# V reload tiles in other buffers with waits per token block, the last score round one V block later, and attention steps moved within the Wo projection

## The chip, the cores and the metric

The kernel runs on the 8 NeuronCores of one Trainium2 chip. Each core does the same work on its own 1024 tokens of 8192; nothing is exchanged between cores. The metric is the device time in microseconds of the slowest core.

## The reference

One adaLN transformer layer on x of shape 8192 x 2048, cut to what matters here:

```python
h = layernorm(x) * (1 + ca) + sa
q, k, v = h @ Wq.T, h @ Wk.T, h @ Wv.T          # 2048 x 2048 each
# per token: 32 x 32 scores over heads (two halves of 16), softmax over heads
att = softmax(q k^T * SCALE)                    # per token
out = (att[:16, :16] - lam * att[16:, 16:]) @ v # 16 x 128 per token
out = out * rsqrt(mean(out * out)) * (1 - LAM_INIT)
x = x + ga * (out @ Wo.T + bo)
h = layernorm(x) * (1 + cb) + sb
x = x + gb * ffn(h)                             # ternary weights, 8-bit activations, Hadamard transform
```

The attention is among the heads of one token, so a token's attention needs all 2048 columns of its own V row and nothing of other tokens.

## The kernel before, in words

Everything is written out by hand: each engine has its own program (`sp_prog`, `pool_prog`, `act_prog`, `pe_prog`, `dve_prog`), an engine runs its program in order, and semaphores connect them. On the SBUF side one large tensor `AR` is cut by `arena(kb, cols)` into homes given in KB per partition.

**Weights.** All float32 weight tiles (1 MB each) come over SP's queue into a ring of four slots, in the fixed order `ring_order`: "G" and "W" tiles are used by the attention half, "M" tiles (`mean`, ACT, line 906) are the feed-forward weights, read once only for the mean of their magnitudes. A slot is loaded again when its tile was used, so an ACT that waits also stops the loads. Each W tile is split by ACT (`w_hi`, line 901) and DVE (`w_lo`, line 1670) into two bf16 tiles.

**V.** TensorE computes V in 64 half blocks (`v_block(vb)`, line 1345, 48 matmuls each); a V block `b = vb // 2` is 256 columns (`c`) by 256 tokens (`tp`), and `VBLK` gives the order: c = 0 to 5 with tp 0 to 3 each, then (6,0) (6,1) (7,0) (7,1) (6,2) (6,3) (7,2) (7,3). So all columns of the token block tp = 0 are there after b = 26, of tp = 1 after b = 27, of tp = 2 after b = 30, of tp = 3 after b = 31. ACT copies each block out of PSUM (`v_evict`, line 945) and stores it to the DRAM tensor `vscr` over its own queue (`v_spill`, line 923); the stores of block b add 16 to `vs_done[b % 3]`.

**Scores.** In four rounds of eight parts the per-token scores are computed between V half blocks: round i runs a part after each of the half blocks S0[i] to S0[i] + 7 (`scores`, line 1371). Each round reads q and k from `Q2` (64 to 80 KB) and `K2` (80 to 96 KB), which POOL's queue fills for the round (`qk_load`, line 783) once the previous round is done. DVE and ACT do the softmax (`sm_front`, `sm_exp`, `sm_back`) and leave the transposed weights in `DT`; the last piece adds to `dt_done`.

**Attention steps.** 32 steps `av(j)` (line 1391, 4 matmuls of 128 x 128) multiply a block-diagonal matrix built by DVE (`bd`, line 1769) with a V tile of 64 tokens, `vgr(u)`, u = j // 2. POOL's queue loads that tile from `vscr` (`vg_load(u)`, line 798, 512 KB in rows of 512 bytes). Steps 0 to 15 stand in the last six V half blocks (from vb = 58, every 16 matmuls), steps 16 to 31 in Wo's tiles by the tables `AV_WO` and `AV_AT`. After a step, ACT and DVE normalise it (`av_slot`), TensorE transposes it two steps later (`tr`, line 1402), and ACT and DVE write the bf16 pairs `AHI`, `ALO` (`a_hi` line 1006, `a_lo` line 1778).

**Wo.** 32 tiles of 48 matmuls (line 1459); tile u needs `w_hi`/`w_lo` of its weights, and the bias step `wo_bias(u-2)` (ACT, line 1062) to have freed its bank. Tiles 0 to 15 use the attention output of the first half, so they need steps 0 to 15; tiles 16 to 31 need all. DVE adds the residual (`x2_make`, line 1828), for which POOL's queue loads rows of x (`xp_load`, line 806) into homes that V's steps leave: `xp_load(12, 16)` goes to 192 to 200 KB, `xp_load(0, 3)` to 96 to 102 KB, where `vev`, the source of the V stores, lies. All four must have landed before `x2_make(0)`.

**POOL's queue** in this stretch is one list in program order: `qk_load(0..3)`, `vg_load(0..2)`, a wait for `dt_done` 16, `xp_load(3, 8)`, `xp_load(12, 16)`, `vg_load(3..8)`, `xp_load(0, 3)`, `vg_load(9)`, `xp_load(8, 12)`, `vg_load(10)`, then the stores of x2 mixed with `vg_load(11..15)`. Its waits are:

```python
if u == 0:
    g.wait_ge(score_done, 8)
    for d in range(3):
        g.wait_ge(vs_done[d], 16 * (10 if d < 1 else 9))   # 28 V blocks stored
elif u == 8:
    for d in range(3):
        g.wait_ge(vs_done[d], 16 * (11 if d < 2 else 10))  # all 32
if u >= 3:
    g.wait_ge(av_done, 2 * (u - 3) + 2)
```

Of the kernel before, what the change touches and what calls it, by code (L numbers as in the profile page):

```python
# [45 lines left out]
def build_program():  # L46
# [51 lines left out]
    def sem(name):  # L98
        return nc.semaphore(name).__enter__()
# [3 lines left out]
    def arena(kb, cols):  # L103
        return AR[:, int(kb * KB):int(kb * KB) + cols]
# [64 lines left out]
        return arena(64 + 4 * (u % 2), 1024)  # L169

    def vgr(u):
        return arena(72 + 4 * (u % 3), 1024)

    def outs(j):
        return arena(84 + 2 * (j % 4), 512)
# [127 lines left out]
    vs_done = [sem(f"vs_done{i}") for i in range(3)]  # L303
# [77 lines left out]
    def unit_id(n):  # L381
        if n < NA:
            return n, 0
        if n < NAB:
            return LEAD + (n - NA) // 2, (n - NA) % 2
        return NB + n - NAB, 1
# [47 lines left out]
    for n in range(NA, NAB):  # L434
        k, h = unit_id(n)
# [39 lines left out]
        return arena(128 + 8 * (pos[("F", t)] % NRING), 1024).bitcast(I16)  # L475


    S0 = (5, 19, 33, 47)
    SMB = {}
    for i in range(4):  # L480
        SMB[(S0[i] + 5) // 2] = (i, 0)
        SMB[(S0[i] + 9) // 2] = (i, 1)

# [26 lines left out]
    AV_WO = {}  # L510
    AV_AT = {}
    for u in range(32):
        AV_AT[u] = []
        for k in (0, 24):
            if (1, 24) <= (u, k) and len(AV_WO) < 16 and (u % 2 == 0 or k == 24 * (u == 1)):
                AV_AT[u].append(NAVIN + len(AV_WO))
                AV_WO[u, k] = AV_AT[u][-1]
    TR_TAIL = {}
# [186 lines left out]
    def pool_prog(g):  # L705
# [81 lines left out]

        def vg_load(u):
            if u == 0:
                g.wait_ge(score_done, 8)  # L790
                for d in range(3):
                    g.wait_ge(vs_done[d], 16 * (10 if d < 1 else 9))
            elif u == 8:
                for d in range(3):
                    g.wait_ge(vs_done[d], 16 * (11 if d < 2 else 10))
            if u >= 3:
                g.wait_ge(av_done, 2 * (u - 3) + 2)
            g.dma_start(
                out=vgr(u).rearrange("p (g e) -> p g e", e=128),
                in_=vscr.rearrange("t (j e) -> (t j) e", e=128)[  # L800
                    u * 1024:(u + 1) * 1024, :].rearrange("(g p) e -> p g e", p=128)
            ).then_inc(vg_ld[u % 3], 16)

        def xp_load(f0, f1):
            kb = 96 + 2 * f0 if f0 < 8 else 184 + 2 * (f0 - 8)
            g.dma_start(
                out=arena(kb, 512 * (f1 - f0)).rearrange("p (f t) -> p f t", t=512),
                in_=xT[f0 * 128:f1 * 128, 0:512].rearrange("(f p) t -> p f t", p=128)
            ).then_inc(xp_ld, 16)
# [3 lines left out]
        for u in range(3):  # L813
            vg_load(u)
        g.wait_ge(dt_done, 16)
        xp_load(3, 8)
        xp_load(12, 16)
        for u in range(3, 9):
            vg_load(u)
        xp_load(0, 3)  # L820
        vg_load(9)
        g.wait_ge(v_done, 32)
        xp_load(8, 12)
        vg_load(10)
        un = 11
        for u in range(32):
            while un < 16 and 2 * (un - 3) + 1 in [j for w in range(u + 1) for j in AV_AT[w]]:
# [371 lines left out]
    def pe_prog(t):  # L1199
# [206 lines left out]
        for vb in range(64):  # L1406
# [3 lines left out]
            for i in range(4):  # L1410
                if S0[i] <= vb < S0[i] + 8:
                    scores(i, vb - S0[i])

# [841 lines left out]
    with nc.Block() as blk:  # L2255
        @blk.sync
        def _(q):
            sp_prog(q)

        @blk.gpsimd  # L2260
        def _(g):
            pool_prog(g)

        @blk.scalar
        def _(s):
            act_prog(s)

        @blk.tensor
        def _(t):
            pe_prog(t)  # L2270

        @blk.vector
        def _(v):
            dve_prog(v)
# [62 lines left out]
```

## Time and profile before

| what | value |
|---|---|
| median of 3 runs | 3122.53 us (3116.73 to 3131.20) |
| the profiled execution, its own time | 3148.34 us |
| its span, slowest core (core 5) | 3146.8 us |
| spans of cores 0 to 7 | 3118.3, 3094.3, 3112.8, 3099.3, 3132.5, 3146.8, 3095.4, 3111.4 us |
| mean granted TensorE clock of cores 0 to 7 | 0.974, 0.981, 0.977, 0.980, 0.968, 0.966, 0.981, 0.978 |
| busy on core 5: TensorE, DVE, ACT, POOL | 95%, 57%, 45%, 6% of the span |
| moved by DMA | 850.78 MB, mean 270 GB/s |

The profile is of one execution, and all its rows are of core 5 unless another core is named. Times in rows are us from the start of the span. V runs from about 830 to 1254 us, Wo from 1254 to 1625 us, and the feed-forward half to the end. A row of the timeline is a run of like instructions: its start, its length, and in brackets how long the engine sat idle before it and what released it.

### The profile page before, as it was taken

What the parts mean: (1) busy time and instruction counts of PE and PEld (TensorE: products, weight loads), DVE (VectorE), ACT (ScalarE), POOL (GpSimd) and SP (SyncE); (2) the same over time, 40 slices, a digit from 0 to 9 for tenths busy, and PEclk for the clock granted to TensorE, in tenths of its full rate; (3) what the DMA queues carried; (4) which work ended last, traced back from release to release, by engine and by line L of the source; (5) the groups of instructions that cost most, each with busy time, mean ns of one, the idle gap of its engine ahead of it and who ended that gap; (6) DMA issues with size and microseconds to landing.
All of it is one profiled execution on the core that took longest, in us unless ns stands there. A gap on an engine that the chain in (4) does not pass through costs nothing.

```text
span 3146.8 us, 49666 instructions; the slowest of 8 cores (3094.3 to 3146.8 us)
## 1 busy us (share of the span) xinstructions
PE 3004.1 (95%) x19204; PEld 1743.4 (55%) x19204; DVE 1793.9 (57%) x1863; ACT 1401.5 (45%) x1583; POOL 183.3 (6%) x260
## 2 busy tenths in 40 slices
PE   6899999999999999999997999999999987989999
PEld 1344444444688888454443444444444434878888
DVE  4553323213233235455667887687687698988741
ACT  4343333313455457676857566665666421110100
POOL 0000000000000001100011020011010000000000
PEclk8999998899999999999999999999999998989999
DMA  9999989949999997889987898799989665676754
GB/s 297 309 303 300 318 290 290 305 143 324 286 294 280 284 301 229 293 312 309 319 290 245 287 307 279 253 286 314 290 267 322 230 217 165 231 245 216 267 178 140
DMA packets 177255, 850.78 MB, mean 270 GB/s; under 512 B 16512, under 2 KB 57472, under 8 KB 95488
## 3 DMA queue, kind: packets, MB, share of 16 engines
q1 hardware_dynamic: 97552, 680.06, 66.9%
q0 software_dynamic: 28672, 113.26, 10.7%
q10 hardware_dynamic: 50800, 54.27, 5.8%
q8 instruction: 157, 2.57, 0.3%
q14 instruction: 74, 0.61, 0.1%
HBM read 746.87 MB, written 100.66 MB: 269 GB/s over the span
## 4 chain that ended last, share of the span: by engine, by line
PE 66%; DMA 15%; DVE 7%; DVEq 4%; ACT 3%; issue 3%; ACTq 1%; SPq 1%; POOL 0%; another core or an unknown queue 0%; POOLq 0%
PE PS L1516 22%; PE PS L1265 17%; PE PS L1573 7%; PE PS L1345 7%; PE PS L1459 6%; DMA AR<-wmP 3%; DMA AR<-qscr 2%; DMA AR<-wP 2%; DMA AR<-wgP 2%; DMA AR<-wuP 1%; PE PS L1371 1%; DMA AR<-uscr 1%; PE PS L1279 1%; ACT AR L1095 1%; DVEq L2197 1%
## 5 line engine op out<-in xcount | busy, mean ns | idle before, releaser
L1516 PE MATMUL PS<-AR 128*128 128x512 bf16 x4096 | 914.2, 382 | 0.0
L1516 PEld LDWEIGHTS PS<-AR 128*128 128x128 bf16 (+1 forms) x4096 | 395.5, 99 | 503.7 <-issue 54.8
L1265 PE MATMUL PS<-AR 128*128 128x512 bf16 x2784 | 638.4, 395 | 3.0 <-ACT AR L935 3.0
L906 ACT ACTIVATE AR<-AR 128x2048 f32<-128x2048 f32 x192 | 375.7, 1958 | 309.2 <-DMA AR<-wgP 170.3
L1573 PE MATMUL PS<-AR 128*128 128x256 bf16 x4096 | 461.5, 277 | 28.9 <-DVE AR L2115 17.8
L1265 PEld LDWEIGHTS PS<-AR 128*128 128x128 bf16 x2784 | 281.2, 101 | 359.0 <-issue 108.6
L1573 PEld LDWEIGHTS PS<-AR 128*128 128x128 fp8e4 x4096 | 405.6, 99 | 84.3 <-issue 32.9
L1095 ACT ACTIVATE AR<-AR,ppt 128x2048 int16<-128x2048 f32 x192 | 376.8, 1990 | 51.3 <-DMA AR<-wgP 25.1
L1670 DVE TENSOR_TENSOR AR<-AR 128x2048 bf16<-128x2048 f32 x80 | 184.4, 2305 | 370.0 <-ACT AR L901 370.0
L1345 PE MATMUL PS<-AR 128*128 128x256 bf16 x3072 | 347.1, 274 | 0.0
L1459 PE MATMUL PS<-AR 128*128 128x512 bf16 x1536 | 339.2, 382 | 3.8 <-ACT AR L1062 3.8
L1345 PEld LDWEIGHTS PS<-AR 128*128 128x128 bf16 x3072 | 299.4, 98 | 37.2
L1628 DVE SCALAR_TENSOR_TENSOR AR<-AR,CST 128x2048 f32<-128x2048 f32 x60 | 141.1, 2352 | 224.5 <-DMA AR<-wmP 223.7
L1459 PEld LDWEIGHTS PS<-AR 128*128 128x128 bf16 x1536 | 150.9, 98 | 183.8 <-issue 10.1
L1193 ACT ACTIVATE AR<-AR 128x4096 f32<-128x4096 f32 x16 | 57.9, 3619 | 321.1 <-DVE AR L2039 317.2
L901 ACT ACTIVATE AR<-AR 128x2048 bf16<-128x2048 f32 x80 | 154.3, 1928 | 104.3 <-DMA AR<-wP 95.7
L1151 ACT ACTIVATE AR<-AR 128x512 f32<-128x512 f32 x128 | 80.6, 630 | 258.5 <-DVE AR L2178 258.4
L2158 DVE TENSOR_TENSOR AR<-AR,PS 128x512 f32<-128x512 f32 x128 | 87.4, 683 | 59.6 <-PE PS L1516 54.8
L2178 DVE TENSOR_TENSOR AR<-PS,AR 128x512 f32<-128x512 f32 x128 | 88.0, 688 | 49.6 <-PE PS L1485 44.8
L935 ACT ACTIVATE AR<-PS 128x512 f32<-128x512 f32 x64 | 37.3, 588 | 150.5 <-PE PS L1265 97.4
L1828 DVE SCALAR_TENSOR_TENSOR AR<-AR,mvec 128x512 f32<-128x512 f32 x32 | 24.0, 751 | 124.6 <-ACT AR L1062 103.1
L2196 DVE TENSOR_TENSOR AR<-PS,AR 128x256 f32<-128x256 f32 x64 | 26.9, 420 | 114.9 <-PE PS L1573 114.9
(194 smaller groups left out, 2532.2 us busy)
## 6 DMA issues: line engine op xcount, KB each, us to landing
AR<-wgP SPq DMA_DIRECT2D x128, 1024.0 KB, 10.5
AR<-wuP SPq DMA_DIRECT2D x128, 1024.0 KB, 10.8
AR<-wdP SPq DMA_DIRECT2D x128, 1024.0 KB, 9.9
AR<-wmP SPq DMA_DIRECT2D x96, 1024.0 KB, 11.0
AR<-wP SPq DMA_DIRECT2D x80, 1024.0 KB, 11.3
AR<-tD SPq DMA_DIRECT2D x64, 1024.0 KB, 6.2
AR<-uscr ACTq DMA_DIRECT2D x12, 2048.0 KB, 23.9
tD<-AR POOLq DMA_DIRECT2D x64, 256.0 KB, 9.0
```

The source lines that it names most:

```text
L901: s_.activation(whi(w), ring_slot("W", w), AF.Copy).then_inc(whi_done, 1)
L906: s_.activation(sl, sl, AF.Abs, accum_out=redp[:, m:m + 1]).then_inc(mean_done, 1)
L1095: s_.activation(stage16(t), ring_slot("F", t), AF.Identity, scale=ppt[:, col:col + 1]).then_inc(conv_done, 1)
L1265: mm = t.matmul(bank, wt[:, ci * 128:(ci + 1) * 128], HH[:, half, q, ci, :], start=(k == 0), stop=(k == 47))
L1345: mm = t.matmul(vbank(b)[:, (tb % 2) * 256:(tb % 2) * 256 + 256], HH[:, tb // 4, q, ci, (tb % 4) * 128:(tb % 4) * 128 + 128], wt[:, (ci % ...
L1459: mm = t.matmul(pbk[u % 2], wt[:, ci * 128:(ci + 1) * 128], mv[:, ci * 512:(ci + 1) * 512], start=(k == 0), stop=(k == 47))
L1516: mm = t.matmul(bank[:, :], w[:, ci * 128:(ci + 1) * 128], H2Q[h][:, ci * 512:(ci + 1) * 512], start=(ci == 0), stop=(ci == 15))
L1573: mm = t.matmul(pbk[i % 4][:, 0:256], w[:, kk * 128:(kk + 1) * 128], zpart(qi, g, c)[:, x * 256:(x + 1) * 256], start=(c == 0 and g == 0 a ...
L1628: v.scalar_tensor_tensor(acc, w, cfm[:, ci:ci + 1], acc, op0=ALU.mult, op1=ALU.add).then_inc(gemv_done, 1)
L1670: v.tensor_tensor(wlo(w), ring_slot("W", w), whi(w), op=ALU.subtract).then_inc(wlo_done, 1)
L2158: v.tensor_tensor(gt(m), gt(m), ubank[m % 2][:, :], op=ALU.mult).then_inc(prod_done, 1)
L2178: v.tensor_tensor(gt(n), gbank[n % 2][:, :], GS[:, h * 512:(h + 1) * 512], op=ALU.mult).then_inc(scale_done, 1)
```

## The change

It does four things.

1. `vgr(0)` and `vgr(1)` get homes at 192 and 196 KB; the other tiles stay at 72, 76 and 80 KB by u % 3. Those three overlap `Q2` and `K2`, the two new homes don't.
2. The waits of `vg_load` are per token block: u = 0 waits for 27 stored V blocks and no longer for the scores; u = 2 waits for the last scores; u = 4 for 28 blocks; u = 8 for 31. The wait for all 32 moves behind `vg_load(10)`, in front of `xp_load(0, 3)`. In POOL's list `xp_load(12, 16)` moves behind `vg_load(4)`, since it overwrites the homes of tiles 0 and 1, and `vg_load(9)` and `vg_load(10)` move in front of `xp_load(0, 3)` and of the wait for the last V block.
3. The last score round starts one half block later (S0[3] is 48, not 47).
4. In Wo, step 16 stands at the start of tile 2 where it stood in the middle of tile 1; the 16 steps follow the same pattern (two in even tiles, one in odd ones) up to tile 12, so each comes one place later, and the last two transposes stand in tiles 13 and 14, not 12 and 13.

```diff
     def vgr(u):
-        return arena(72 + 4 * (u % 3), 1024)
+        return arena(192 + 4 * u if u < 2 else 72 + 4 * (u % 3), 1024)
...
-    S0 = (5, 19, 33, 47)
+    S0 = (5, 19, 33, 48)
...
-            if (1, 24) <= (u, k) and len(AV_WO) < 16 and (u % 2 == 0 or k == 24 * (u == 1)):
+            if u >= 2 and len(AV_WO) < 16 and (u % 2 == 0 or k == 0):
...
         def vg_load(u):
             if u == 0:
+                for d in range(3):
+                    g.wait_ge(vs_done[d], 16 * 9)
+            elif u == 2:
                 g.wait_ge(score_done, 8)
+            elif u == 4:
                 for d in range(3):
                     g.wait_ge(vs_done[d], 16 * (10 if d < 1 else 9))
             elif u == 8:
                 for d in range(3):
-                    g.wait_ge(vs_done[d], 16 * (11 if d < 2 else 10))
+                    g.wait_ge(vs_done[d], 16 * (11 if d < 1 else 10))
...
         xp_load(3, 8)
-        xp_load(12, 16)
         for u in range(3, 9):
             vg_load(u)
+            if u == 4:
+                xp_load(12, 16)
+        vg_load(9)
+        vg_load(10)
+        for d in range(3):
+            g.wait_ge(vs_done[d], 16 * (11 if d < 2 else 10))
         xp_load(0, 3)
-        vg_load(9)
         g.wait_ge(v_done, 32)
         xp_load(8, 12)
-        vg_load(10)
```

The kernel's lines after `vg_load` move down by up to 7 (line 1391 becomes 1398, 1459 becomes 1466). How the instructions stand:

On POOL, from the last q loads to the first store of x2 (L798 is `vg_load`, L806 is `xp_load`), before:

```order
L783 DMA AR<-qscr 64x4096 x2
L798 DMA AR<-vscr 128x8x128 [waits score_done,vs_done0,vs_done1,vs_done2]
L798 DMA AR<-vscr 128x8x128 x2
L806 DMA AR<-xT 128x5x512 [waits dt_done]
L806 DMA AR<-xT 128x4x512
L798 DMA AR<-vscr 128x8x128 [waits av_done] x5
L798 DMA AR<-vscr 128x8x128 [waits vs_done0,vs_done1,vs_done2,av_done]
L806 DMA AR<-xT 128x3x512
L798 DMA AR<-vscr 128x8x128 [waits av_done]
L806 DMA AR<-xT 128x4x512 [waits v_done]
```

and now (L802 is `vg_load`, L810 is `xp_load`):

```order
L783 DMA AR<-qscr 64x4096 x2
L802 DMA AR<-vscr 128x8x128 [waits vs_done0,vs_done1,vs_done2]
L802 DMA AR<-vscr 128x8x128
L802 DMA AR<-vscr 128x8x128 [waits score_done]
L810 DMA AR<-xT 128x5x512 [waits dt_done]
L802 DMA AR<-vscr 128x8x128 [waits av_done]
L802 DMA AR<-vscr 128x8x128 [waits vs_done0,vs_done1,vs_done2,av_done]
L810 DMA AR<-xT 128x4x512
L802 DMA AR<-vscr 128x8x128 [waits av_done] x3
L802 DMA AR<-vscr 128x8x128 [waits vs_done0,vs_done1,vs_done2,av_done]
L802 DMA AR<-vscr 128x8x128 [waits av_done] x2
```

The first two V tiles stand ahead of the wait for the scores, one x load went two V tiles back, and the last two V tiles of this list went ahead of the other x loads.

On TensorE, where the last score round begins (L1345 is V, L1371 the scores), before:

```order
L1345 MATMUL PS<-AR 128x256 [waits vev_done]
L1345 MATMUL PS<-AR 128x256 x95
L1371 MATMUL PS<-AR 32x32 [waits qk_ld0,qk_ld1,qk_ld2,qk_ld3,smsub_done]
L1371 MATMUL PS<-AR 32x32 x31
L1345 MATMUL PS<-AR 128x256 [waits wlo_done,whi_done,vev_done]
L1345 MATMUL PS<-AR 128x256 x47
```

and now (V is L1352, the scores are L1378):

```order
L1352 MATMUL PS<-AR 128x256 [waits vev_done]
L1352 MATMUL PS<-AR 128x256 x95
L1352 MATMUL PS<-AR 128x256 [waits wlo_done,whi_done,vev_done]
L1352 MATMUL PS<-AR 128x256 x47
L1378 MATMUL PS<-AR 32x32 [waits qk_ld0,qk_ld1,qk_ld2,qk_ld3,smsub_done]
L1378 MATMUL PS<-AR 32x32 x31
```

One half block of V, 48 matmuls, came ahead of the round's first part and its wait for q and k.

On TensorE at the start of Wo (L1459 is Wo, L1391 a step, L1402 a transpose), before:

```order
L1459 MATMUL PS<-AR 128x512 x72
L1391 MATMUL PS<-AR 128x128 x4
L1459 MATMUL PS<-AR 128x512 x24
L1391 MATMUL PS<-AR 128x128 x4
L1459 MATMUL PS<-AR 128x512 x24
L1391 MATMUL PS<-AR 128x128 x4
L1402 MATMUL PS<-CST,AR 128x128 x4
```

and now (L1466, L1398 and L1409):

```order
L1466 MATMUL PS<-AR 128x512 x96
L1398 MATMUL PS<-AR 128x128 x4
L1466 MATMUL PS<-AR 128x512 x24
L1398 MATMUL PS<-AR 128x128 x4
L1466 MATMUL PS<-AR 128x512 x24
L1398 MATMUL PS<-AR 128x128 x4
L1409 MATMUL PS<-CST,AR 128x128 x4
```

Step 16 has 96 Wo matmuls ahead of it, not 72.

## Rows read from the trace of the kernel before

**Rows 1.** Part 1 of the page: TensorE's share of the span.
```profile
PE 3004.1 (95%) x19204; PEld 1743.4 (55%) x19204; DVE 1793.9 (57%) x1863; ACT 1401.5 (45%) x1583; POOL 183.3 (6%) x260
```

**Rows 2.** Groups of TensorE by line: form, busy and mean ns, idle before, releaser.
```profile
L1459 PE MATMUL PS<-AR 128*128 128x512 bf16 x1536 | 339.2, 382 | 3.8 <-ACT AR L1062 3.8
...
L1371 PE MATMUL PS<-AR 64*32 64x32 f32 x2048 | 47.1, 293 | 4.0 <-DMA AR<-qscr 3.2 <-DMA AR<-kscr 0.8
...
L1391 PE MATMUL PS<-AR 128*128 128x128 f32 x256 | 35.8, 285 | 9.2 <-DMA AR<-vscr 9.2
```

**Rows 3.** Timeline of TensorE, last score round to Wo: start, length, work, idle before.
```profile
1127.04 1.46 PE L1371 MATMUL PS<-AR 64*32 64x32 f32 x64 [2.18 <-DMA AR<-qscr]
1128.43 5.41 PE L1345 MATMUL PS<-AR 128*128 128x256 bf16 x48
...
1167.53 1.47 PE L1371 MATMUL PS<-AR 64*32 64x32 f32 x64
...
1175.70 15.89 PE L1345 MATMUL PS<-AR 128*128 128x256 bf16 x144
1196.81 2.04 PE L1391 MATMUL PS<-AR 128*128 128x128 f32 x8 [5.22 <-DMA AR<-vscr]
...
1254.48 15.70 PE L1459 MATMUL PS<-AR 128*128 128x512 bf16 x72
1274.19 2.05 PE L1391 MATMUL PS<-AR 128*128 128x128 f32 x8 [4.02 <-DMA AR<-vscr]
...
1296.88 10.52 PE L1459 MATMUL PS<-AR 128*128 128x512 bf16 x48
```

**Rows 4.** Timeline of POOL's DMA issues: start, length, work, idle before.
```profile
1184.98 2.69 POOL L798 DMA_DIRECT2D AR<-vscr  x3 [94.34 <-DMA vscr<-AR]
1190.42 1.65 POOL L806 DMA_DIRECT2D AR<-xT  x2 [2.75 <-DVE AR L1761]
...
1262.34 0.88 POOL L798 DMA_DIRECT2D AR<-vscr  x1 [34.02 <-DMA vscr<-AR]
```

**Rows 5.** Chain of waits in order of time: start, length, what.
```profile
1090.12 36.67 DMA AR<-qscr
...
1181.94 2.38 DMA vscr<-AR
...
1184.98 11.49 DMA AR<-vscr
```

**Rows 6.** Windows: PE, PEld, DVE, ACT, POOL busy, PEclk, DMA share, GB/s.
```profile
1160.00:1170.00 10.00, 10.00 (x194) 8.80 (x193) 5.15 (x10) 5.45 (x6) 0.00 (x0) 1.00 1.00 360
...
1178.00:1187.00 9.00, 9.00 (x85) 8.06 (x83) 6.44 (x11) 5.19 (x6) 2.02 (x3) 1.00 0.20 74
...
1196.80:1201.60 4.80, 4.79 (x25) 4.00 (x26) 0.00 (x0) 2.58 (x10) 0.00 (x0) 0.55 1.03 330
...
1274.00:1284.00 10.00, 9.81 (x41) 5.71 (x42) 2.09 (x3) 2.78 (x11) 0.57 (x1) 0.72 0.76 258
```

**Rows 7.** DMA issues of POOL and ACT: form, KB, us from issue to landing.
```profile
AR<-xT POOLq DMA_DIRECT2D x1, 1024.0 KB, 20.2
...
vscr<-AR ACTq DMA_DIRECT2D x1, 256.0 KB, 5.7
...
vscr<-AR ACTq DMA_DIRECT2D x1, 256.0 KB, 12.9
```

**Rows 8.** Timelines of ACT and DVE: start, length, work, idle before.
```profile
1169.04 0.37 ACTq L923 DMA_DIRECT2D vscr<-AR  x1
...
1281.82 0.75 DVE L1828 SCALAR_TENSOR_TENSOR AR<-AR,mvec 128x512 f32<-128x512 f32 x1 [21.57 <-DMA AR<-xT]
...
1418.82 0.69 ACT L1062 ACTIVATE AR<-PS,CST 128x512 f32<-128x512 f32 x1 [5.35 <-PE PS L1459]
```

**Rows 9.** Waits of TensorE on cores 4 and 7, 820 to 1500 us: total, times, longest.
```profile
PE PS L1391 <- DMA AR<-vscr: 4.2, 3, 2.8
...
PE PS L1391 <- DMA AR<-vscr: 9.9, 2, 6.6
```

## The prediction, on record before the changed kernel ran

> **What bounds the kernel now.** I read the page first: TensorE is busy for 95% of the span [rows 1], so its idle time, some 143 us of 3146.8, is what a change of waits can win. The groups of TensorE by line come next; of all this idle time only 9.2 us lie before the attention steps (for V tiles read back from DRAM) and 4.0 us before the scores (for q and k) [rows 2]. The change touches nothing else. TensorE's timeline then shows where they lie: 2.18 us at 1127.04 before the first part of the last score round, 5.22 us at 1196.81 before step 0 and 4.02 us at 1274.19 before step 16 [rows 3]. Other losses, at the start, in the first feed-forward units and at the end, stay as they are.
>
> **What the two reload waits cost.** A wait also costs what comes after it. From 1196.8 on the granted clock is 0.55 for 4.8 us, and from 1274 on 0.72 for 10 us, with TensorE busy for nearly all of both windows [rows 6]; before the two waits it was 1.00, and what it did before the clock fell was wait. Against full clock that is 4.8 x 0.45 = 2.2 us and 10 x 0.28 = 2.8 us. So step 0 costs 5.2 + 2.2 = 7.4 us and step 16 costs 4.0 + 2.8 = 6.8 us.
>
> **Part 1: the first two V tiles, earlier.** Before, POOL issues the tiles at 1184.98 [rows 4], after the store of the 28th block was issued at 1181.94 and landed 2.38 us later; the first tile lands after 11.49 us, at 1196.5 [rows 5]. It is due when V's last free stretch ends, 1175.70 + 15.89 = 1191.6 [rows 3]. Now it waits for the 27th block, whose store ACT issued at 1169.04 [rows 8], right after the half block that ended at 1167.5, where the next score part began [rows 3]. In the new order that half block ends one score part earlier (1.4 us) and without the wait of 2.18 us, at 1163.9, so the store goes out at 1165.4; it may be held to some 1168 by the two M tiles ahead of it on ACT, as DMA is full there (share 1.00) [rows 6]. Stores issued in this stretch took 5.7 us, or 12.9 us under the fullest load [rows 7], so the store has landed at 1171 to 1181; I take 1174. The reload is then issued about 10.5 us earlier than before. With the same 11.5 us it lands at 1186, while step 0 is now due at 1191.6 - 2.2 = 1189.4. I expect no wait, with 3 us in hand, more because DMA has a hole (share 0.20 from 1178 to 1187 [rows 6]) into which the load now falls. The worst ends, a store at 1181 and 11.5 us, give 1192.5, a wait of 3.1 us in place of 5.2. Gain 7.4 us, ends 2 and 7.4.
>
> The Trainium skill's page "DMA: Bandwidth & Descriptors" (section "Anatomy of one DMA — SWDGE (gpsimd) path") puts a POOL transfer at about 2.0 us plus bytes over 436 GB/s, by which I estimate 3.2 us for this 512 KB tile; then it would have been there at 1188.2, step 0 would never have waited, and this term would be 0. The row's 11.49 us and the wait of 5.22 us say otherwise, so the sum goes by the row.
>
> **What is queued behind the new waits.** Tile 2 now waits for the last score part. That part ends at 1181.0 - 2.2 + 1.5 - 1.4 = 1178.9: the half block ahead of it takes 5.4 us and one part 1.4 us [rows 3]. Tile 2 is due at step 4, about 11.5 us after step 0 (steps come every 3 us), at 1201: cover 22 us. The softmax of the last piece now starts 3 to 4 us later against the clock; before, the x load that waits for its end went out at 1190.42 [rows 4], so it goes out near 1191 to 1194. Tile 3 stands behind it and waits for step 1 anyway (1193). It is due at step 6, 1207, and has one x load of 1.25 MB ahead of it where there were two of 2.25 MB; the longest x load took 20.2 us with both and two V tiles in the queue [rows 7]. I take half of that, landing at about 1203, and cost it at nothing; without that cover it is a wait of 1 to 4 us. DVE's block diagonal for step 0 needs the last score part and 5 us of DVE work, 1184 against 1189.4: hidden.
>
> **Part 2: the second reload, tile 8.** Before, it is issued at 1262.34 after the 32nd block's store [rows 4]. Now it waits for the 31st, which is done two half blocks and their steps earlier (5.4 us and three steps with their transposes of 1.3 us each, twice: an estimate of 18 us), and step 16 itself comes 24 matmuls later. Issue near 1237 and 11.5 us to land give 1249 against a due time after 96 Wo matmuls, 1247 + 21 = 1268. It is there by far: gain 6.8 us, and no other end worth a bound. Steps, transposes and their matmuls are the same number, so moving them costs nothing by itself.
>
> **Part 3: the score round.** The q and k loads are issued at 1088 to 1090 in both, and the last lands at 1126.8, 36.67 us after issue [rows 5]. The part is due at 1124.9 before and one half block, 5.4 us, later now [rows 3]: the 2.18 us go. The clock was not lost there. Gain 2.2 us.
>
> **Part 4: x rows, later in the queue.** `x2_make(0)` waited on DVE until 1281.82 for x loads that shared the queue with three V tiles [rows 8]. Now two x loads (1.75 MB) go out alone after the last store, near 1255 in new time, and land at about 1267 to 1275 (12 to 20 us; rows 7 has the 20.2). TensorE needs DVE's work behind them first at the transpose in front of Wo tile 3, near 1281, and that work is some 9 us: the deadline is 1272. Likely hidden or a little late; the cover is 5 us, and beyond it each us late is a us lost. I take 0, ends 0 and -3.
>
> **Does the gain survive Wo?** Per Wo tile of 10.5 us [rows 3] the ring wants 3 MB, so DMA nearly bounds it. But ACT waits 5.35 us for TensorE in one tile at 1418.82 [rows 8]: there ACT and the ring are ahead, and an earlier TensorE is followed. I take the whole gain through.
>
> **Sum.** 7.4 + 6.8 + 2.2 = 16.4 us on core 5, so its profiled 3148.3 would be 3131.9. Other cores lose less: core 4 waits 4.2 us in all, core 7 9.9 us in two [rows 9]; with 2 to 3 us of clock for each long wait they win 7 to 15 us. The median run, 3122.5, is 0.8% under the profiled one, and which core ends it isn't known. I take 13 us: **3109.5 us**. A measurement of this kernel can tell about 0.5% (15.6 us) from no change, so this lies inside it.
>
> **Rivals.**
> - *The earlier transfers meet a full DMA.* The page "DMA: Bandwidth & Descriptors" of the Trainium skill (section "Issuing engines are not separate DMA queues") says that all queues run on the same 16 engines, so an earlier issue buys no bandwidth; DMA's share of 1.00 from 1160 to 1170 [rows 6] agrees. As a mechanism here: the store lands at 1181, step 0 still waits 3 us with 2 us of clock, x rows are 3 us late, and Wo takes back some. For it speaks the full stretch, against it the hole at 1178 and ACT's slack. Gain 2 to 7 us, 3118. Chance 0.17.
> - *It wins more.* ACT and the ring no longer stand still for steps 0 and 16 and for x rows, and the 3.8 us that Wo's tiles wait for ACT [rows 2] go too. Gain 16.4 + 3.8 = 20 us, 3102. Chance 0.11.
> - *Slower: x rows come too late.* They are now last in POOL's list, behind all V tiles and the last store. If they took the 36.67 us of the q load [rows 5], they would land at 1292, DVE would hold back the transposes by 20 us, plus 2.8 us of clock, and 16.4 - 22.8 leaves 6 us lost: 3129. It decides from a landing after 1272, and turns the sign from about 1286. Against it: these are long rows, and x loads took at most 20.2 us [rows 7]. With it I count a longer spell of lower clock in these runs. Chance 0.11.
> - *The change doesn't do what it says:* then step 0 or 16 still waits for V tiles; this is in the first rival.
>
> **How the numbers follow.** The forecast has 0.61, of which 0.14 lies past 15.6 us. Faster: 0.14 + 0.10 of the second rival = 0.24. Slower by over 15.6 us: 0.06 of the third. The rest, 0.70, is within 0.5%. The range 3097 to 3127 takes the forecast (3105 to 3117), the first rival, the second to its middle and the third up to 3127.
>
> **What would show it.** Right: no wait for V tiles before the steps, no wait for q before the last round, granted clock 1.00 from step 0 to Wo tile 3, and POOL's first V issue near 1174. Wrong: a wait before step 0, 6 or 16, or before the transpose in front of tile 3 released by DVE behind x rows; or TensorE's waits for ACT in Wo's second half (3.8 us now) grown by what was won.

## The result and the profile after

| | before | changed |
|---|---|---|
| time, median of all 22 runs of each (us) | 3130.76 | 3115.49 |
| ratio, 95% interval | | 0.9961 [0.9946, 0.9976] |
| span of the profiled execution, slowest core (us) | 3146.8 (core 5) | 3115.7 (core 1) |
| own time of that execution (us) | 3148.3 | 3117.26 |
| stage V to Wo, mean of 8 cores (us) | 790.2 | 782.7 |
| of it V / Wo (us) | 420.9 / 369.3 | 416.1 / 366.6 |

The change wins 12 us by the ratio (7 to 17 by its interval); the forecast was 13. In a second, slower state the cores of one die show a lower granted clock: the medians count executions in it, the ratios leave them out, and the stage times of e1 and e9 below, whose profiles show it, are not compared. The two spans should not be compared directly: on core 5 of before the matmuls of line 1265, far from the change, took 638.4 us, and on core 1 of the page after they take 607.7. So I use a stage: from the first V matmul to the start of the last Wo matmul, read for each core of one execution. The cores scatter by 4 to 6 us, so a mean of 8 is good to about 2 us and a difference of two means to about 3.

The page of the changed kernel, core 1: the share of TensorE and the group of Wo (columns as in [rows 1, 2]).

```profile
PE 2975.3 (95%) x19204; PEld 1736.3 (56%) x19204; DVE 1794.5 (58%) x1863; ACT 1405.0 (45%) x1583; POOL 183.2 (6%) x260
...
L1466 PE MATMUL PS<-AR 128*128 128x512 bf16 x1536 | 339.5, 382 | 6.0 <-ACT AR L1069 6.0
```

TensorE's timeline on core 5, the core of [rows 3]: start, length, work, idle before. The groups are the first and the last part of the last score round, the free stretch of V, step 0, the start of Wo, step 16 and the transpose ahead of tile 3.

```profile
1089.07 1.48 PE L1378 MATMUL PS<-AR 64*32 64x32 f32 x64
...
1136.33 1.53 PE L1378 MATMUL PS<-AR 64*32 64x32 f32 x64
1137.79 10.65 PE L1352 MATMUL PS<-AR 128*128 128x256 bf16 x96
1148.28 1.06 PE L1398 MATMUL PS<-AR 128*128 128x128 f32 x8
...
1203.80 20.88 PE L1466 MATMUL PS<-AR 128*128 128x512 bf16 x96
1224.52 1.05 PE L1398 MATMUL PS<-AR 128*128 128x128 f32 x8
...
1238.24 0.63 PE L1409 MATMUL PS<-CST,AR 128*128 128x128 f32 x4 [0.53 <-DVE AR L1798]
```

All three waits of [rows 3] are gone, and the step takes 1.06 us where it took 2.04: the clock no longer falls there. Core 5's stage went from 794.8 to 776.0 us, 18.8 us against the 16.4 forecast. On all eight cores the waits for V tiles fell from a mean of 6.4 us to one wait of 1.6 us, on core 0 (step 10).

Core 1, now the slowest, shows what the change costs. Its timeline of TensorE:

```profile
1158.35 1.06 PE L1398 MATMUL PS<-AR 128*128 128x128 f32 x8
...
1213.95 20.88 PE L1466 MATMUL PS<-AR 128*128 128x512 bf16 x96
...
1246.81 1.05 PE L1398 MATMUL PS<-AR 128*128 128x128 f32 x8
1253.44 1.09 PE L1409 MATMUL PS<-CST,AR 128*128 128x128 f32 x4 [5.58 <-DVE AR L1798]
1254.32 12.98 PE L1466 MATMUL PS<-AR 128*128 128x512 bf16 x48
```

Its windows around that wait (columns as in [rows 6]):

```profile
1240.00:1247.80 7.80, 7.80 (x45) 4.57 (x42) 3.71 (x4) 4.82 (x6) 0.56 (x1) 1.00 0.10 40
1247.80:1253.40 5.60, 0.07 (x1) 0.00 (x0) 4.68 (x7) 5.46 (x22) 1.46 (x2) 0.92 0.95 307
1253.40:1258.00 4.60, 4.56 (x13) 2.21 (x14) 3.78 (x5) 3.89 (x4) 0.55 (x1) 0.50 1.00 289
1258.00:1268.00 10.00, 10.00 (x48) 4.92 (x47) 4.27 (x5) 4.53 (x14) 0.00 (x0) 0.94 0.99 325
```

Its timeline of DVE:

```profile
1242.13 0.75 DVE L1835 SCALAR_TENSOR_TENSOR AR<-AR,mvec 128x512 f32<-128x512 f32 x1 [22.41 <-DMA AR<-xT]
1242.97 0.43 DVE L1841 COPY AR<-AR 128x512 f32<-128x512 f32 x1
1243.32 2.29 DVE L1677 TENSOR_TENSOR AR<-AR 128x2048 bf16<-128x2048 f32 x1
...
1248.14 0.75 DVE L1835 SCALAR_TENSOR_TENSOR AR<-AR,mvec 128x512 f32<-128x512 f32 x1 [2.20 <-ACT AR L1069]
...
1249.87 2.29 DVE L1677 TENSOR_TENSOR AR<-AR 128x2048 bf16<-128x2048 f32 x1 [0.20 <-ACT AR L908]
...
1252.40 0.69 DVE L1798 TENSOR_TENSOR AR<-PS,rmst 128x512 f32<-128x512 f32 x1
```

And its chain of waits in order of time:

```profile
1214.89 12.85 DMA vscr<-AR
...
1229.12 12.92 DMA AR<-xT
```

Read from the bottom: the last V store takes 12.85 us, only then does POOL issue the last x rows, and they land 12.92 us later, 28.1 us after Wo began. `x2_make(0)` waits for them on DVE. The product of step 16 (line 1798) stands behind it, a second `x2_make` that waits 2.20 us for ACT, and two halves of weight tiles (line 1677), 10.3 us in all. The transpose ahead of tile 3 waits 5.58 us, and the clock after it is 0.50 for 4.6 us and 0.94 for 10 us: another 2.3 + 0.6 us. DMA is nearly idle (share 0.10) just before, since what would free the weight ring, DVE's line 1677 and ACT's M tiles, stands behind the same wait: SP issues no weight load from 1226.06 to 1245.68. Core 1's stage grew from 789.0 to 793.0 us. By core, 0 to 7, this wait is 2.4, 5.6, 2.3, 1.7, 0, 0.5, 0.2 and 0 us; none is seen before.

### The profile page after: what moved, and what is told of

It is laid out like the page before. It is cut to its first block, busy times and chain, and to the rows that moved or that the text cites. A ratio compares the mean times of both kernels' runs of the same rounds, so it can differ in the third digit from the quotient of the medians.

```text
span 3115.7 us, 49672 instructions; the slowest of 8 cores (3087.3 to 3115.7 us)
## 1 busy us (share of the span) xinstructions
PE 2975.3 (95%) x19204; PEld 1736.3 (56%) x19204; DVE 1794.5 (58%) x1863; ACT 1405.0 (45%) x1583; POOL 183.2 (6%) x260
## 4 chain that ended last, share of the span: by engine, by line
PE 69%; DMA 13%; DVE 7%; DVEq 4%; ACT 3%; issue 2%; ACTq 0%; another core or an unknown queue 0%; POOL 0%; SPq 0%; POOLq 0%
PE PS L1523 21%; PE PS L1272 19%; PE PS L1352 8%; PE PS L1580 7%; PE PS L1466 6%; DMA AR<-wP 3%; DMA AR<-wuP 2%; DMA AR<-uscr 2%; DMA AR<-wgP 1%; PE PS L1286 1%; DVEq L2204 1%; PE PS L1378 1%; DMA AR<-wmP 1%; DMA AR<-xT 1%; DMA AR<-qscr 1%
## 5 line engine op out<-in xcount | busy, mean ns | idle before, releaser
L1523 PE MATMUL PS<-AR 128*128 128x512 bf16 x4096 | 917.3, 383 | 0.0
L1272 PE MATMUL PS<-AR 128*128 128x512 bf16 x2784 | 607.7, 382 | 0.0
L1102 ACT ACTIVATE AR<-AR,ppt 128x2048 int16<-128x2048 f32 x192 | 377.3, 1992 | 57.7 <-DMA AR<-wgP 25.3
L1352 PE MATMUL PS<-AR 128*128 128x256 bf16 x3072 | 347.3, 274 | 0.7 <-DVE AR L1677 0.7
L1466 PE MATMUL PS<-AR 128*128 128x512 bf16 x1536 | 339.5, 382 | 6.0 <-ACT AR L1069 6.0
L1352 PEld LDWEIGHTS PS<-AR 128*128 128x128 bf16 x3072 | 299.7, 98 | 37.9 <-issue 0.7
L1466 PEld LDWEIGHTS PS<-AR 128*128 128x128 bf16 x1536 | 151.1, 99 | 186.7 <-issue 13.2
L1963 DVE TENSOR_SCALAR AR<-AR 128x2048 bf16<-128x2048 int16 x96 | 66.8, 696 | 48.8 <-ACT AR L1102 47.4
```

The lines of the kernel that those rows point to most:

```text
L1102: s_.activation(stage16(t), ring_slot("F", t), AF.Identity, scale=ppt[:, col:col + 1]).then_inc(conv_done, 1)
L1272: mm = t.matmul(bank, wt[:, ci * 128:(ci + 1) * 128], HH[:, half, q, ci, :], start=(k == 0), stop=(k == 47))
L1352: mm = t.matmul(vbank(b)[:, (tb % 2) * 256:(tb % 2) * 256 + 256], HH[:, tb // 4, q, ci, (tb % 4) * 128:(tb % 4) * 128 + 128], wt[:, (ci % ...
L1466: mm = t.matmul(pbk[u % 2], wt[:, ci * 128:(ci + 1) * 128], mv[:, ci * 512:(ci + 1) * 512], start=(k == 0), stop=(k == 47))
L1523: mm = t.matmul(bank[:, :], w[:, ci * 128:(ci + 1) * 128], H2Q[h][:, ci * 512:(ci + 1) * 512], start=(ci == 0), stop=(ci == 15))
```

## The experiments

Columns: ratio to before (95% interval, where it was timed); stage mean and longest core; waits of TensorE, mean of eight cores, for V tiles, and ahead of the first Wo transpose (line 1798); then `x2_make(0)`'s start after Wo's start. Each row is the changed kernel with the one edit named, except where it says before.

| run | ratio | stage, longest | V tiles | first transpose | x2 after Wo |
|---|---|---|---|---|---|
| before | 1 | 790.2, 794.9 | 6.4 | 0 | 27.6 |
| changed | 0.9961 [0.9946, 0.9976] | 782.7, 793.0 | 0.2 | 1.6 | 24.0 |
| e1 before + steps' move | 1.0011 [0.9967, 1.0055] | not compared | 3.8 | 5.3 | 28.2 |
| e2 steps undone | 0.9971 [0.9936, 1.0007] | 786.0, 795.0 | 0 | 0.2 | 23.7 |
| e3 scores undone | 1.0006 [0.9956, 1.0055] | 789.4, 799.7 | 0 | 3.5 | 26.1 |
| e4 homes undone | 0.9932 [0.9878, 0.9986] | 784.1, 788.7 | 0 | 0.4 | 22.9 |
| e5 x loads swapped | 0.9962 [0.9933, 0.9990] | 783.6, 792.3 | 0 | 1.1 | 23.5 |
| e6 steps from tile 2, middle | 1.0002 [0.9958, 1.0046] | 781.7, 785.4 | 0 | 0 | 22.8 |
| e7 store earlier | 0.9992 [0.9944, 1.0040] | 782.7, 789.0 | 0 | 0.6 | 23.0 |
| e8 several together | 0.9981 [0.9920, 1.0041] | 782.7, 788.0 | 0.1 | 0 | 25.3 |
| e9 tile 0 waits for 28 blocks | | not compared | 0.2 | 0.5 | 23.1 |
| e10 reload part alone | | 790.2, 797.4 | 0 | 1.4 | 25.3 |
| e11 x rows loaded twice | | 791.9, 798.2 | 0 | 7.9 | 30.5 |
| e12 e5 and e6 together | 0.9965 [0.9954, 0.9977] | 783.8, 794.5 | 0 | 0 | 23.6 |

Every timed interval overlaps that of the changed kernel, so the times don't order the variants, and what follows rests on waits and stage times. The two do not always go together: e6, e7 and e8 are as short in the stage as the changed kernel, but the interval of each one's ratio contains 1.

**e1, the steps' move alone**, on the kernel before:

```diff
-            if (1, 24) <= (u, k) and len(AV_WO) < 16 and (u % 2 == 0 or k == 24 * (u == 1)):
+            if u >= 2 and len(AV_WO) < 16 and (u % 2 == 0 or k == 0):
```

> Kernel before with the steps' table of the change alone (step 16 at the start of Wo tile 2). Theory (each wait is its own and worth its length plus the clock after it): the wait of 3 to 4 us before step 16 goes on all cores, since the reload that landed some 20 us after Wo's start now has 21 us; the wait before step 0 stays as before (0 to 6.6 us by core). But x rows are then late for the transpose ahead of Wo tile 3, since x loads still stand behind a V tile: a new wait there, released by DVE, of 5 to 12 us, more than in the changed kernel. Time: 0 to 6 us slower than the changed kernel would need for the other parts, about 3 us faster to 4 us slower than before. Rival (the transposes don't hang on x rows): no wait at the transpose, and 6 us faster than before.

Step 16's wait went on seven cores (core 7 still waits 3.1 us there), step 0's stayed on six (0.7 to 5.7 us), and the wait at the first transpose came on all eight, 2.8 to 7.2 us. Core 3's POOL issues, then its TensorE at step 0:

```profile
1158.64 2.69 POOL L798 DMA_DIRECT2D AR<-vscr  x3 [92.05 <-DMA vscr<-AR]
1164.12 1.65 POOL L806 DMA_DIRECT2D AR<-xT  x2 [2.79 <-DVE AR L1761]
```

```profile
1170.96 2.04 PE L1391 MATMUL PS<-AR 128*128 128x128 f32 x8 [5.68 <-DMA AR<-vscr]
```

The transpose's wait is not due to later x rows: `x2_make(0)` starts at 28.2 us, as before (27.6). Its deadline moved. On core 5 of the kernel before, DVE makes step 16's product with one weight half between it and `x2_make(0)`, 3.7 us after the latter's start at 1281.82 [rows 8], and the first transpose stands at 1289.94, which is 35.5 us after Wo's start at 1254.48 [rows 3]. DVE, then TensorE:

```profile
1283.00 2.29 DVE L1670 TENSOR_TENSOR AR<-AR 128x2048 bf16<-128x2048 f32 x1
...
1285.52 0.69 DVE L1791 TENSOR_TENSOR AR<-PS,rmst 128x512 f32<-128x512 f32 x1
```

```profile
1289.94 0.60 PE L1402 MATMUL PS<-CST,AR 128*128 128x128 f32 x4
```

With the product's 0.7 us, `x2_make(0)` had until 35.5 - 4.4 = 31 us after Wo's start. But 6.8 of the 35.5 us are step 16's own wait and clock: once that is gone, 24.3 us are left. In the changed kernel the transpose is due 33.9 us after Wo's start (core 5: 1237.71 against 1203.80), and the product, a place later, comes 10.3 + 0.7 us after `x2_make(0)` starts (core 1 above): 22.9 us. The step's wait for its V tile had been the cover of the x rows, and the move of the steps takes another 1.4 us from it.

**e2, the steps' move undone:**

```diff
-            if u >= 2 and len(AV_WO) < 16 and (u % 2 == 0 or k == 0):
+            if (1, 24) <= (u, k) and len(AV_WO) < 16 and (u % 2 == 0 or k == 24 * (u == 1)):
```

> Changed kernel with the steps' table of before (step 16 in the middle of Wo tile 1). Theory: V tile 8 waits only for 31 blocks and is there at step 16, so no wait for V tiles; the first transpose in Wo stands earlier, in the middle of tile 2, about 7 us before its place in the changed kernel, so it waits 7 to 13 us for DVE, which is behind x rows: slower than the changed kernel by about 6 us. Rival (the steps' move is what took the wait before step 16 away): a wait for V tiles of 3 to 4 us at step 16 comes back.

No core waits for a V tile: the wait for 31 blocks is enough for step 16. The first transpose waits 1.6 us on core 5 and at most 0.2 us elsewhere, not the 7 to 13 us that were expected. Transposes further on wait up to 6.7 us for DVE's other product (line 1785). The stage is 3.3 us longer than the changed kernel's, which is within what a difference of two means can show.

**e3, the score round back:**

```diff
-    S0 = (5, 19, 33, 48)
+    S0 = (5, 19, 33, 47)
```

> Changed kernel with the last score round one half block earlier again (S0 47). Theory as predicted: only the wait for q ahead of the round comes back, 0 to 2 us by core, and nothing else: 1 us slower than the changed kernel, no difference that can be measured. Rival (after the result: the 27th block's store lands late, so it is the round's move, which leaves a part of 1.4 us between the last store and step 0, that hides the reload): waits for V tiles before step 0 of 1 to 4 us come back on some cores, and 2 to 4 us are lost.

On core 0 the wait for q is back ahead of the last round:

```profile
1098.12 1.49 PE L1378 MATMUL PS<-AR 64*32 64x32 f32 x64 [2.64 <-DMA AR<-qscr]
```

No core waits for a V tile. The stage is 789.4 us, 6.7 longer than with the move, and only 0.8 us under that of before. Of the 6.7 some 5 are seen as waits. The waits before scores are 4.7 us on the mean for 1.6; of these 3 us more, 1.4 stand before the last round, and the rest before earlier rounds, which the edit doesn't touch. The first transpose's is 3.5 for 1.6, since `x2_make(0)` starts 2.1 us later after Wo's start: the last V store lands later, 11.6 us after Wo's start on the mean for 9.3. Why it does is open.

**e4, the homes back**, and tile 0 waits for the scores again:

```diff
-        return arena(192 + 4 * u if u < 2 else 72 + 4 * (u % 3), 1024)
+        return arena(72 + 4 * (u % 3), 1024)
...
+                g.wait_ge(score_done, 8)
```

> Changed kernel with all V tiles in their old three homes, so that tile 0 waits again for the last score part as well as for 27 stored blocks; everything else as changed. Theory as predicted (the early issue of tiles 0 and 1 is what removes the wait): issue moves to 1.5 us after the last half block with scores, 0 to 9 us later by core, and a wait of 2 to 5 us before step 0 comes back on most cores with 2 us of clock: 4 to 6 us slower. Rival (in the changed kernel POOL still issued tile 0 within 2 us of the scores' end on 5 of 8 cores, because the 27th store landed late; so the homes buy little): no wait or under 1 us before step 0, time the same as the changed kernel's.

No core waits for a V tile, and the stage and the ratio are no worse. Tile 0 is issued 9.5 us before step 0 on the mean, for 12.3 in the changed kernel. The other homes buy nothing that these runs can show.

**e5, the two last x loads swapped:** rows 8 to 11 ahead of the wait for the last store, rows 0 to 2 last.

```diff
+        g.wait_ge(v_done, 32)
+        xp_load(8, 12)
         for d in range(3):
             g.wait_ge(vs_done[d], 16 * (11 if d < 2 else 10))
         xp_load(0, 3)
-        g.wait_ge(v_done, 32)
-        xp_load(8, 12)
```

> Changed kernel with the last two x loads swapped in POOL's list: rows 8 to 11, which need only V to be done, now go ahead of the wait for the last V store, rows 0 to 2 behind it. Theory (the first transpose in Wo waits for DVE, which waits for x rows that land last): 1 MB less stands behind the last store, so x2_make(0) starts 3 to 6 us earlier against Wo's start, and the wait released by DVE's outs step (0.5 to 5.6 us on five cores of the changed kernel) is under 1 us on all. Time 2 to 4 us less than the changed kernel's. Rival (the last store's own landing sets it): x2_make(0) moves by under 2 us and the wait stays.

`x2_make(0)` starts 0.5 us earlier on the mean; the first transpose still waits 4.0 us on core 2 and 3.2 us on core 4. On core 2 the chain's last V store and last x load, here and then in the changed kernel:

```profile
1222.15 16.64 DMA vscr<-AR
...
1239.39 8.28 DMA AR<-xT
```

```profile
1220.36 9.29 DMA vscr<-AR
...
1231.02 13.13 DMA AR<-xT
```

The load behind the store got faster and the store slower. The 1 MB load now goes out just ahead of the store, and the two land together, on every core within 0.9 us of each other. The store lands 13.2 us after Wo's start on the mean, for 9.3 in the changed kernel, and this takes back what the smaller load behind it wins.

**e6, the steps half a tile later still:**

```diff
-            if u >= 2 and len(AV_WO) < 16 and (u % 2 == 0 or k == 0):
+            if (2, 24) <= (u, k) and len(AV_WO) < 16 and (u % 2 == 0 or k == 0):
```

> Changed kernel with steps 16 and 17 one place later still (16 in the middle of Wo tile 2, 17 at tile 3), so that the first transpose stands ahead of tile 4, not 3. Theory (its deadline is what x rows miss): 12 us more, no wait released by DVE's outs step on any core; the waits released by a_lo (2 to 4 us on four cores), which come with late W tiles, stay. Time 2 to 4 us less than the changed kernel's. Rival (DVE is held by late W tiles, not by x rows): a wait of the same length comes back at the later transpose.

The first transpose waits on no core. Its stage is the shortest of all, by less than the error (781.7, longest core 785.4), and its ratio is not better.

**e7, the stores of V blocks 25 and 26 (counted from 0) ahead of ACT's M tiles**, as those behind them already are:

```diff
-            if b >= 28:
+            if b >= 26:
...
-            if 1 <= b < 28:
+            if 1 <= b < 26:
```

> Changed kernel with ACT's V stores of blocks 25 and 26 issued right after their copy, ahead of the two M tiles of that round. Theory (the 27th store goes out 1 to 4 us after its copy because ACT first waits for an M tile from the ring, and then lands late in a full DMA): the store is issued within 1 us of the copy; POOL issues V tile 0 earlier by 2 to 4 us on cores 0, 1, 2, 7-like (where it came at the scores' end or later). No wait before step 0 in either kernel, so the time is the same as the changed kernel's within 1 us. Rival (the landing alone is late): V tile 0's issue does not move.

From POOL's issue of tile 0 to step 0 there are now 16.1 us on the mean, for 12.3 in the changed kernel: the M tiles and the store's own flight held the reload back, as on core 1, where it was issued at 1150.38, 13.7 us after the 27th store and 8.0 us before step 0. The stage is the same (782.7): nothing was waiting for it.

**e8, the edits of e5, e6 and e7 together**, with `xp_load(12, 16)` behind `vg_load(7)` and two M tiles moved from Wo into V:

```diff
-    VB_MEANS = [2] * 32
+    VB_MEANS = [2 + 2 * (b == 27) for b in range(32)]
...
-    WO_MEANS = [(2 if u < 2 else 3 - 2 * (u % 2 == 0) if u < 17 else 2 if u < 25 else 1)
+    WO_MEANS = [(2 if u < 2 or u in (3, 5) else 3 - 2 * (u % 2 == 0) if u < 17 else 2 if u < 25 else 1)
...
-            if u == 4:
+            if u == 7:
                 xp_load(12, 16)
```

> Changed kernel with the swap of x loads, the steps one place later, the early stores, the x load of rows 12 to 15 moved from behind V tile 4 to behind V tile 7, and two M tiles moved from Wo tiles 3 and 5 into V block round 27, where ACT stood idle for 8 us and DMA's share was low. Theory: no wait for V tiles, none released by the outs step, and the a_lo waits in Wo tiles 3 to 5 (late W tiles) fall from a mean of 5.1 us per core to about 3, since the ring has 2 MB less to bring there. Time 5 to 8 us less than the changed kernel's, 0.6% under before. Rival (DMA is full over the whole stretch from V's end to Wo's end, so M tiles moved ahead only crowd out others): V's last rounds get longer by what Wo wins.

Wo is 1.9 us shorter and V 1.9 us longer; the sum stays. This is what the rival says, that what is taken out of Wo is paid in V, but both differences are within the error, and the run holds five edits at once: it isn't shown.

**e9, tile 0 waits for 28 blocks again**, as it did before the change:

```diff
-                    g.wait_ge(vs_done[d], 16 * 9)
+                    g.wait_ge(vs_done[d], 16 * (10 if d < 1 else 9))
```

> Changed kernel in which V tile 0 waits for 28 stored blocks, as before, not 27; homes, score round and steps as changed. Theory (each of homes, score round and block wait was seen or is now seen to be enough or not by itself; undoing the homes or the round alone brought no wait back): if the 27-block wait is what removes the wait before step 0, POOL issues tile 0 some 4 us after the last V half block before step 0's two (as before), step 0 is due 12 us after that half block (10.6 before), and with landings of 8 to 11 us a wait of 0 to 4 us comes back on most cores. Rival (the full DMA after the long wait was to blame, not the issue time): no wait on any core.

No core waits at step 0 (cores 3 and 5 wait 0.9 and 1.0 us at step 6), though the tile is issued 7.1 us before its step on the mean (6.6 on core 3). Core 3's POOL, then TensorE at step 0:

```profile
1157.62 2.69 POOL L802 DMA_DIRECT2D AR<-vscr  x3 [91.93 <-DMA vscr<-AR]
1166.18 0.88 POOL L810 DMA_DIRECT2D AR<-xT  x1 [5.87 <-DVE AR L1768]
```

```profile
1164.20 1.06 PE L1398 MATMUL PS<-AR 128*128 128x128 f32 x8
```

In e1 on core 3 the same tile, issued behind the same 28 blocks, landed 12.0 us after its issue; here it landed after 5.7, and on all eight cores after 4.8 to 6.2. In e1 it goes both ways: on cores 0 and 2 step 0 starts 7.1 and 7.0 us after the tile's issue, with a wait of at most 0.3 us. So the tile's own time is 5 to 7 us, and on about half of the cores of e1 something adds 4 to 5. What differs on the queue is that two x loads, 2.25 MB, follow the V tiles after 5.5 us in e1, before the tile has landed, and one of 1.25 MB after 8.6 us here, when it has. That is the score round's doing: the first x load waits for the end of the softmax (`dt_done`), which now comes half a V block later. The DMA issues of core 5, before and in the changed kernel, are in keeping with it (KB each, median us to landing):

```profile
AR<-vscr POOLq DMA_DIRECT2D x16, 512.0 KB, 12.5
```

```profile
AR<-vscr POOLq DMA_DIRECT2D x16, 512.0 KB, 8.2
```

So the tiles land faster, and that is enough without an earlier issue. That the x loads alone make the difference wasn't tried, and in e1 they follow after 5.5 us on the fast cores too.

The Trainium skill's page "DMA: Bandwidth & Descriptors" (section "Issuing engines are not separate DMA queues") says that all queues run on the same 16 engines; by that a load issued just behind another can take bandwidth from it. These rows and those of e5 agree with it, and do not prove it.

**e10, the reload's part alone** (scores and steps both undone).

> Kernel before with the homes, the waits per token block and POOL's new order alone; score round and steps as before. Theory (waits per block do it): no wait for V tiles before step 0 or step 16 on any core, or under 1 us; the first transpose in Wo (now in the middle of tile 2) waits for DVE 3 to 8 us; V and Wo together 785 to 788 us in the mean of the cores (790.2 before, 782.7 in the changed kernel). Rival (score round and steps are needed): V-tile waits of 2 to 4 us stay.

No core waits for a V tile, and the stage is 790.2 us, what it was before the change. The time came back as waits for q (up to 3.7 us) and as transposes that wait for line 1785, 6.4 to 6.5 us on cores 0, 3, 4 and 7. Here and in e3, the two runs with the changed queue and the old score round, the stage is 790.2 and 789.4 us. In the eight runs with the new round that can be compared (all but e9 and e11, whose loads are doubled) it lies between 781.7 and 786.0. So without this move next to nothing is won. Whether it would win as much alone wasn't tried.

**e11, x rows 8 to 11 loaded a second time**, after all x rows are there, with `x2_make(0)` waiting for it:

```diff
+        g.wait_ge(xp_ld, 64)
+        xp_load(8, 12)
...
-                v.wait_ge(xp_ld, 64)
+                v.wait_ge(xp_ld, 80)
```

> Changed kernel that loads x rows 8 to 11 a second time, after all x loads have landed, and lets x2_make(0) wait for it: 1 MB more behind the last V store. It measures what late x rows cost. Theory (the deadline of the transpose ahead of Wo tile 3, beyond which each us late is a us lost): x2_make(0) starts 6 to 12 us later against Wo's start, and the wait released by DVE's outs step grows on every core by about as much less what slack that core had: 6 to 14 us, with clock lost on all. Mean of V and Wo 790 to 795 us. Rival (other work hides it): waits grow by under half of that.

`x2_make(0)` starts 6.5 us later and the first transpose waits 6.3 us more, on the mean: past the deadline each us late is a us of wait. On core 2 the DVE row, then the TensorE row:

```profile
1253.54 0.75 DVE L1837 SCALAR_TENSOR_TENSOR AR<-AR,mvec 128x512 f32<-128x512 f32 x1 [27.09 <-DMA AR<-xT]
```

```profile
1264.85 1.09 PE L1411 MATMUL PS<-CST,AR 128*128 128x128 f32 x4 [10.25 <-DVE AR L1800]
```

The stage grew by 9.2 us, 2.9 more than the wait; that is no more than the error, but it is about what the clock costs behind a long wait on core 1 above. The deadline is 30.5 - 7.9 = 22.6 us after Wo's start; the changed kernel's cores fit it (a start at 21.9, 22.6 and 22.7 us: a wait of 0 to 0.2 us; at 23.1: 0.5; at 28.2: 5.6).

**e12, e5 and e6 together**, timed in five rounds.

> Changed kernel with both: x loads swapped and the steps one place later. Theory: no wait for V tiles and none released by the outs step on any core; a_lo waits of 2 to 5 us stay on some cores. Mean of V and Wo 780 to 782 us, against 782.7 in the changed kernel and 781.7 with late steps alone; ratio to the kernel before 0.994 to 0.996. Rival: no gain over the changed kernel, since late W tiles take what x rows gave.

No wait for V tiles or x rows is left on any core, and the time is that of the changed kernel, 0.9965 for 0.9961. The waits of transposes for line 1785 are 5.7 us on the mean, for 3.7 in the changed kernel. What took the place of the others is seen on core 7, ACT, DVE and TensorE in turn:

```profile
1275.27 1.91 ACT L913 ACTIVATE AR<-AR 128x2048 f32<-128x2048 f32 x1 [7.24 <-DMA AR<-wdP]
1277.09 0.19 ACT L913 ACTIVATION_READ_ACCUMULATOR AR<-AR 128x1 f32 x1
1277.18 0.67 ACT L1069 ACTIVATE AR<-PS,CST 128x512 f32<-128x512 f32 x1
...
1278.02 0.75 DVE L1835 SCALAR_TENSOR_TENSOR AR<-AR,mvec 128x512 f32<-128x512 f32 x1 [11.82 <-ACT AR L1069]
...
1284.59 0.68 DVE L1785 TENSOR_TENSOR AR<-PS,AR 128x512 bf16<-128x512 f32 x1
...
1285.42 1.09 PE L1409 MATMUL PS<-CST,AR 128*128 128x128 f32 x4 [7.17 <-DVE AR L1785]
```

ACT waits 7.24 us for a prefetched weight tile of the feed-forward part; the eviction of a finished Wo tile (line 1069) stands behind it, `x2_make` waits for that, and DVE's products for the attention steps behind that. DMA's share is 0.96 to 1.01 from 1262 to 1280: here DMA sets the pace.

## Why the prediction was right, and where it was not

The time was right, in part by luck: 3109.5 us was forecast, 13 us under the time before, and the ratio gives 12. The waits named were the right ones. The weights of the parts were not. The steps:

- **Part 1, step 0, gain 7.4 us on core 5: the gain was right, the reason in part not.** The wait and its clock went. The forecast had the reload issued 15 us before its step; it was 17.5 us on core 5 but 12.3 on the mean and 8 to 10 on cores 0 to 2. By the step "with the same 11.5 us it lands" those cores should have waited 1.5 to 3.5 us, and didn't. The step that failed is the 11.5 us: they were taken for the tile's own time, but in the changed kernel it landed 4.8 to 8.0 us after its issue. Nor was the earlier issue needed by itself (e9), or the two homes (e4). No run takes the whole reload part out and keeps the other two, so whether it is needed at all is open.
- **Part 2, step 16, gain 6.8 us: right** on every core. It had two cures: the wait for 31 blocks is enough by itself (e2, e10), the steps' move too, but for one core of eight (e1). The step "moving them costs nothing by itself" failed in its reason: the wait that goes and the step that moves bring the deadline of the x rows from 31 to 22.9 us after Wo's start (e1), and later transposes wait less for line 1785 (e2). Its net was a gain of about 3 us, no more than the error.
- **Part 3, q, gain 2.2 us: right in its place, far too small.** Without it the stage loses 6.7 us (e3), of which some 5 are seen as waits. Parts 1 and 2, 14.2 of the 16.4 us, removed every wait for V tiles and yet give the stage 0.8 us without it (e3 against before), with an error of about 3.
- **Part 4, x rows: this is where the forecast of 0 fell, inside its ends only on the mean.** The landing was 22 to 28 us after Wo's start, where 20 to 28 were forecast. The deadline, 25 us, was 22.6 in truth: the "9 us" of DVE work were 11.0, with a wait of 2.20 us for ACT in it that the row of before [rows 8] could not show. The mean wait is 1.6 us with about 1 us of clock, and on core 1 it is 5.6 and 2.9 us, past the end of -3. A wait at this transpose behind x rows was on the prediction's list of signs of being wrong, and five of eight cores show it. The mechanism, the place and the slope of the third rival were right (e11); its landing of 36.67 us never came near.
- **"I take the whole gain through": partly wrong.** The eight cores' V-tile waits of 6.4 us, the clock behind them (an estimate of 4 us, from 2 to 3 us for each long wait) and q should have given about 11 us; the stage shows 7.5. The missing 3 to 4 us are the x rows and the waits for line 1785, which grew from a mean of 2.8 to 3.7 us in all. In e10 and e12 such waits take back most of what was won or saved: the rival in which earlier work meets a full DMA describes Wo, if not the reload. Its other sign, TensorE's longer waits for ACT in Wo, is 6.0 us on core 1 for 3.8 before, but on the mean of the cores 4.5 for 4.4: it isn't seen.

That the total still fits is luck in two ways. On core 5, which the forecast was worked out for, the stage won 18.8 us where 16.4 were forecast; cores 0 to 4 and 6 won 9.6, -4.0, 2.5, 5.5, 6.6 and 4.8 us, mostly under the 7 to 15 forecast for them, and core 7 won 16.9. And the time is that of the slowest core over many executions, while the stage is known from one execution of each kernel: of the 12 us its mean shows 7.5. The rest isn't located, though the errors allow the two to be the same. From which parts the gain came is known only as far as the stage means go: the scores' move 4 to 7 us (4.2 by e10 against e2, 6.7 by e3), the steps' move about 3, the reload's part nothing without the other two (e10).

## What to carry to other kernels

A transfer's time to landing, read from a trace, is not its own: here the same 512 KB took 5 to 13 us, and a 256 KB store landed 3.9 us later when a 1 MB load went just ahead of it (e5). Before you move an issue, look at what is issued around it and whether that could go later. A wait that you remove may have been the cover of another transfer: work out that transfer's deadline without the wait, from the in-order lists of both engines, and not from the trace as it stands. Price each part of a change by undoing it alone: here hardly anything was won without the part forecast smallest, a score round moved by 48 matmuls. And after two waits are removed, remove the next one on purpose (here e12) and see whether the time follows; where it doesn't, look for what feeds the stage.

## What the runs showed of the hardware

- The 32 stores of 256 KB on core 5 of the kernel before landed 2.4 to 30.0 us after ACT issued them, half of them within 12.5 us.
- After a wait of 5.58 us TensorE's granted clock was 0.50, its lower level, for 4.6 us, and 0.94 over the next 10. By the windows that is 2.9 us more, so this wait cost half as much again. With the x rows held back on purpose (e11) the stage lost 9.2 us for 6.3 us of wait, which agrees within the error.
- A V tile of 512 KB issued under the same condition landed after 7 us on some cores and after 12 on others of one execution (e1), and after 4.8 to 6.2 us where the x loads followed later (e9).
